# Macaron block with a selective scan: norms, transposes and the projection to delta moved at the joints of stages

## The diff under test

- At the end of a feed-forward (from the second on) and of a gate stage, VectorE keeps two or three parts of the last duo back, does the residual sum (`add_acc`) and, where it was not prepared, the norm of the next stage, and then the parts it kept.
- Transposes of the prepared stages behind a feed-forward or gate stage (now also those of `("m", 2)`, `(2, 0)` and `(1, 3)`) stand in TensorE's queue ahead of the last output matmuls of the stage before. The norm that a gate stage prepares moves from its first tile to its fourth.
- Behind the convolution of chunks 1 to 3, VectorE does no part ahead of the sums of the dt/B/C norm, and two parts instead of four ahead of `x_low`; ScalarE copies `xT` between the two halves of a decay. In a feed-forward that is prepared, two parts stand ahead of `x_low` instead of four.
- For chunks 0 and 3, whose scans begin at the head of the stage (`alone`), all eight projections to delta are done at once in the four banks of `dA` and `st`, and ScalarE does the eight softplus in one visit. TensorE waits ahead of chunk 3's for the end of the scans of chunk 2. The loads of B and C are issued after the first half of `finish_mamba` instead of after the second, for all chunks.

```diff
--- before.py
+++ after.py
...
 NEXT = {("m", 0): (1, 1), ("m", 1): (1, 2), (1, 2): ("g", 0), ("g", 0): ("m", 2), ("m", 2): (2, 0), (2, 0): ("g", 1), ("g", 1): (1, 3), ("m", 3): (2, 1), (2, 1): ("g", 2), (2, 2): ("g", 3)}
 PREPARED = list(NEXT.values())
-EARLY = [n for n in PREPARED if n[0] == "g"]
+EARLY = [b for a, b in NEXT.items() if a[0] != "m"]
 TAIL = {b: a[1] for a, b in zip(STAGES, STAGES[1:]) if a[0] == "m"}
...
 NORM_AT = DT - 3
+NORM_OUT = 3
 OPENS = {stage: "head" if STARTS[stage] == PER_CHUNK * c else "tiles" for stage, c in TAIL.items()}
...
+def alone(c):
+    return "head" in [OPENS[stage] for stage in TAIL if TAIL[stage] == c]
 def place(d):
...
         tp = [g[:, :, :].rearrange("p a t -> p (a t)") for g in gu]
         wi = [[a[:, 0:T], a[:, T:2 * T]] for a in acc]
         dt_p = [wi[1], wi[0]] * 2
+        dt_idle = [[a[:, s, :] for s in range(2)] for a in (dA[0], dA[1], st[:, 0, :, :], st[:, 1, :, :])]
         x_in_s = [sem(f"x_loaded{c}") for c in range(NC)]
...
                 late = behind(("g", c)) if behind(("g", c)) not in PREPARED else None
                 duos(before)
                 for n in range(DT):
-                    duos(tiles[n], {0: nxt, DT - 1: late}.get(n))
+                    duos(tiles[n], {NORM_OUT: nxt, DT - 1: late}.get(n))
             schedule(ffn, mamba, out)
...
                 d = decayed[0]
                 c, p, jj, h = place(d)
                 if s == 0 and p == 0 and h == 0:
-                    act.wait_ge(mx_s, DT * c + 2 * jj + 2)
+                    act.wait_ge(mx_s, DT * (c + 1) if alone(c) else DT * c + 2 * jj + 2)
                 if d:
                     act.wait_ge(scan_s, 2 * d + s - 1)
                 for i in range(QN):
...
                             y_init(j - 3)
                     act.wait_ge(wx_s, c + 1)
                     nc.scalar.activation(ssq.rearrange("p a e -> p (a e)"), acc[1][:, 0:TT * SSM], ACT.Square).then_inc(sq_s, 1)
-                    duos(behind[0])
+                    decay(0)
+                    transposed(nxt)
+                    decay(1)
                     for j in (DT - 2, DT - 1):
                         y_init(j)
                 else:
...
                         nc.scalar.activation(ssm[:, tt, :], tp[tt][:, 0:SSM], ACT.Copy).then_inc(ssm_s, 1)
                     for j in range(DT // 2):
                         y_init(j)
-                transposed(nxt)
                 if not by_pe(c):
+                    transposed(nxt)
                     for j in range(DT // 2, DT):
                         y_init(j)
                 duos(behind[1])
...
                         act.wait_ge(bcst_s, 16 * c)
                         act.wait_ge(wdt_s, DT * c)
                     nc.scalar.activation(ssmT[:], acc[0][0:SSM, 0:T], ACT.Copy).then_inc(ssmT_s, 1)
-                for j in range(4 * half, 4 * half + 4):
+                for j in range(0, DT if half == 0 else 0) if alone(c) else range(4 * half, 4 * half + 4):
                     act.wait_ge(wdt_s, DT * c + j // 2 * 2 + 2)
-                    nc.scalar.activation(delta2[:, c % 2, j, :], dt_p[j // 2][j % 2], ACT.Softplus, bias=dtb_sb[:, j:j + 1]).then_inc(mx_s, 1)
-                if half:
+                    nc.scalar.activation(delta2[:, c % 2, j, :], (dt_idle if alone(c) else dt_p)[j // 2][j % 2], ACT.Softplus, bias=dtb_sb[:, j:j + 1]).then_inc(mx_s, 1)
+                if half == 0:
                     stored[0] += 1
                     load_bc()
...
                         act.wait_ge(gm_s, DT * c + n - 1)
                     nc.scalar.activation(tbuf[:, s, :], gu[s][:, 0, :], ACT.Tanh, scale=0.5).then_inc(gt_s, 1)
                     duos(tiles[n])
-                    if n == 1 and nxt:
+                    if n == NORM_OUT + 1 and nxt:
                         normed(nxt)
             schedule(ffn, mamba, out)
...
             def ffn(layer, c, nxt):
                 f = ffn_index(layer, c)
                 before, tiles = PLAN[layer, c]
-                if (layer, c) not in PREPARED:
+                if f == 0:
                     norm((layer, c))
                 if (layer, c) not in TAIL:
-                    parts(min(DUO * before, 2 * QN))
+                    ahead = min(DUO * before, QN if (layer, c) in PREPARED else 2 * QN)
+                    parts(ahead)
                     x_low(layer, c)
-                    parts(max(DUO * before - 2 * QN, 0))
+                    parts(DUO * before - ahead)
                 def a_part(it, s):
                     n = IT * f + 2 * it + s
...
                     parts(min(DUO * tiles[n], 1))
                     a_part(it, s)
                     h_part(it, s)
-                    parts(max(DUO * tiles[n] - 1, 0))
+                    rest = max(DUO * tiles[n] - 1, 0)
+                    kept = min(rest, 2) if n == IT - 1 else 0
+                    parts(rest - kept)
+                    return kept
                 if f == 0:
                     def gate_up_down(i):
...
                         half(n)
                 else:
                     for n in range(IT):
-                        half(n)
+                        kept = half(n)
                         if n == 0 and nxt:
                             norm(nxt)
                 add_acc(layer, c, 0.5 / (SH * SW))
+                if behind((layer, c)) and behind((layer, c)) not in PREPARED:
+                    norm(behind((layer, c)))
+                if f:
+                    parts(kept)
             def mamba(c, nxt):
                 before, tiles, behind = PLAN["m", c]
-                if ("m", c) not in PREPARED:
-                    norm(("m", c))
                 u = u2[:, c % 2, :, :]
                 if c % PER_BATCH == 0:
                     if c:
...
                 tail = DUO * behind[0]
-                parts(min(tail, 2))
                 dve.wait_ge(sq_s, TT + c)
                 nc.vector.tensor_reduce(gsum, ssq.rearrange("p a (g e) -> p a g e", e=N), AX_X, ALU.add).then_inc(gsum_s, 1)
                 dve.wait_ge(gsum_s, c + 1)
...
                 dve.wait_ge(ms0_s, c + 1)
                 for tt in range(TT):
                     nc.vector.tensor_scalar(ms[:, 0, tt:tt + 1], ms[:, 0, tt:tt + 1], 0.25 / R, RMS_EPS, ALU.mult, ALU.add).then_inc(ms_s, 1)
-                parts(min(max(tail - 2, 0), 2))
+                parts(min(tail, 2))
                 x_low(*nxt)
-                parts(max(tail - 4, 0))
+                parts(max(tail - 2, 0))
                 if not by_pe(c):
                     dve.wait_ge(ssm_s, TT)
                 dve.wait_ge(lnw_s, 1)
...
             def out(c, nxt):
                 before, tiles = PLAN["g", c]
-                if ("g", c) not in PREPARED:
-                    norm(("g", c))
                 y = y2[:, c % 2, :, :]
                 def gate(jj, s):
...
                 for n in range(DT):
                     gate(n // 2, n % 2)
                     final(n // 2, n % 2)
-                    duos(tiles[n])
-                    if n == 0 and nxt:
+                    kept = min(DUO * tiles[n], 3) if n == DT - 1 else 0
+                    parts(DUO * tiles[n] - kept)
+                    if n == NORM_OUT and nxt:
                         norm(nxt)
                 add_acc("g", c, 1.0)
+                if behind(("g", c)) not in PREPARED:
+                    norm(behind(("g", c)))
+                parts(kept)
             schedule(ffn, mamba, out)
...
                     pe.wait_ge(x_s, updates(kind, c) - TT)
                 m = STAGES.index((kind, c))
                 earlier = [s[1] for s in STAGES[:m] if s[0] == "m"]
-                if earlier:
+                if earlier and TAIL.get((kind, c)) == earlier[-1] and alone(earlier[-1]):
+                    pe.wait_ge(ssmT_s, earlier[-1] + 1)
+                elif earlier:
                     pe.wait_ge(mx_s, DT * (earlier[-1] + 1))
             def ffn(layer, c, nxt):
                 f = ffn_index(layer, c)
-                if (layer, c) not in TAIL:
+                if (layer, c) not in TAIL and (layer, c) not in EARLY:
                     transposes((layer, c))
                 pe.wait_ge(xlo_s, TT * (f + 1))
...
                     down(last - 1, 1, None)
                     gate_up(last, 1, None)
                     down(last, 0, None)
-                if behind((layer, c)) in EARLY:
-                    transposes(behind((layer, c)))
+                if nxt in EARLY:
+                    transposes(nxt)
                 down(last, 1, 2 * last + 2)
             def slice_in(stage, n):
...
                 return stream[:, n % STREAM, :]
             def mamba(c, nxt):
-                transposes(("m", c))
+                if ("m", c) not in EARLY:
+                    transposes(("m", c))
                 pe.wait_ge(xhi_s, TT * (STAGES.index(("m", c)) + 1))
                 acc_last = [s for s in STAGES[:STAGES.index(("m", c))] if s[0] != "m"]
                 pe.wait_ge(x_s, updates(*acc_last[-1]))
...
```

(16 more changed lines are left out.)

## The program it belongs to

```python
x = x + 0.5 * ffn(layernorm(x))
x = x + ssm(layernorm(x))
x = x + 0.5 * ffn(layernorm(x))

# ffn: I = 1792, int4 weights with a scale for each group of 128 inputs
intermediate = silu(x @ Wg.T) * (x @ Wu.T)
return intermediate @ Wd.T

# ssm: D = 1024, N = 16, R = 32
u, gate = split(x @ W_in.T)
u = silu(conv1d_causal(u, conv_w, K=4) + conv_b)
dt, B, C = split(u @ Wx.T, [R, R + N])          # each: rmsnorm with a weight
delta = softplus(dt @ Wdt.T + dt_bias)
state = exp(delta * A) * state + (delta * u) * B  # for each token in turn
y = (sum(state * C, over N) + u * D_param) * silu(gate)
return y @ W_out.T
```

## Where the time went without the edit

| | before |
|---|---|
| median of 3 runs | 981.48 us (981.12 to 984.94) |
| the profiled execution | 979.29 us, span 977.5 us |
| TensorE matmul busy | 817.1 us (84% of the span) |
| VectorE busy | 719.5 us (74%) |
| GpSimd busy | 674.5 us (69%) |
| ScalarE busy | 424.0 us (43%) |
| granted clock, mean | 0.925 |

### Its profile

The page is one execution under the profiler, slowest core; times in us unless marked ns, Lnnn a source line. Parts: engine busy times, 40 slices in busy tenths (PEclk is TensorE's granted clock), DMA queues, the critical chain, the costliest instruction groups (busy, mean ns, idle before and its releaser), DMA issues. The chain is left out here.

```text
span 977.5 us, 12715 instructions
## 1 busy us (share of the span) xinstructions
PE 817.1 (84%) x4296; PEld 566.4 (58%) x4296; DVE 719.5 (74%) x1298; ACT 424.0 (43%) x1018; POOL 674.5 (69%) x450
## 2 busy tenths in 40 slices
PE   2997878968799788878977799677798859998898
PEld 2664755647676555755655566465465536675575
DVE  5772518986789997879989899887499988953212
ACT  5421463436664443666444344566444434420100
POOL 3220019998789998969998899996599997930000
PEclk9998888979899987979998999898899989999799
DMA  9996320105210234410114301131201430014000
GB/s 305 332 273 208 87 71 18 44 0 162 56 44 1 66 97 130 119 65 1 44 62 144 94 4 44 27 95 54 86 1 44 122 115 1 1 44 108 1 1 22
DMA packets 45377, 78.02 MB, mean 80 GB/s; under 512 B 4448, under 2 KB 19040, under 8 KB 45312
## 3 DMA queue, kind: packets, MB, share of 16 engines
q1 hardware_dynamic: 40704, 60.43, 20.6%
q10 hardware_dynamic: 4608, 16.78, 5.1%
HBM read 72.87 MB, written 4.33 MB: 79 GB/s over the span
## 5 line engine op out<-in xcount | busy, mean ns | idle before, releaser
L404 POOL TENSOR_TENSOR scanbuf<-u,scanbuf 128x1024 f32<-128x1024 f32 x128 | 301.7, 2357 | 48.0 <-DVE st L836 26.3
L557 ACT ACTIVATE dA<-delta,a_sb 128x256 f32<-128x256 f32 x512 | 222.2, 469 | 231.9 <-DVE st L836 228.8
L1124 PE MATMUL acc<-wd,hT_f 128*128 128x512 f32 x448 | 223.1, 627 | 24.2 <-DVE hT_f L922 20.8
L1110 PE MATMUL gu<-xT_f,wg 128*128 128x256 f16 x1344 | 177.8, 286 | 37.3 <-DVE xT_f L813 25.0
L1110 PEld LDWEIGHTS gu<-xT_f,wg 128*128 128x128 f16 x1344 | 135.5, 102 | 111.4 <-issue 66.0
L836 DVE TENSOR_TENSOR_SCAN st<-dA,carry,scanbuf 128x256 f32<-128x256 f32 x256 | 175.9, 742 | 24.2 <-POOL scanbuf L404 14.4
L836 DVE TENSOR_TENSOR_SCAN st<-dA,scanbuf 128x256 f32<-128x256 f32 x256 | 160.5, 681 | 35.7 <-POOL scanbuf L404 17.5
L415 POOL TENSOR_TENSOR scanbuf<-scanbuf 128x512 f32<-128x512 f32 x128 | 162.4, 1269 | 17.5 <-DVE scanbuf L849 17.5
L1110 PE MATMUL gu<-xT_f,wu 128*128 128x256 f16 x1344 | 173.6, 281 | 0.0
L422 POOL TENSOR_TENSOR y<-y,scanbuf 128x512 f32<-128x512 f32 x128 | 162.5, 1269 | 10.9
L849 DVE TENSOR_TENSOR scanbuf<-st,scanbuf 128x1024 f32<-128x1024 f32 x128 | 156.7, 1224 | 5.1
(11 more groups left out here) (83 smaller groups left out, 653.4 us busy)
## 6 DMA issues: line engine op xcount, KB each, us to landing
stream<-in_wstream SPq DMA_DIRECT2D x96, 256.0 KB, 2.7
scanbuf<-bc_scratch ACTq DMA_DIRECT2D x32, 512.0 KB, 4.9
stream<-diag_scratch SPq DMA_DIRECT2D x24, 256.0 KB, 2.7
scanbuf<-in_gate_q SPq DMA_DIRECT2D x6, 512.0 KB, 5.6
scanbuf<-in_gate_s SPq DMA_DIRECT2D x6, 512.0 KB, 6.8
scanbuf<-in_up_q SPq DMA_DIRECT2D x6, 512.0 KB, 7.3
scanbuf<-in_up_s SPq DMA_DIRECT2D x6, 512.0 KB, 8.4
y<-in_down_q SPq DMA_DIRECT2D x12, 256.0 KB, 4.4
```

Of the source, the lines that this page charges most:

```text
L404: nc.gpsimd.tensor_tensor(wbuf[:, 2 * h:2 * h + 2, :, :], u2[:, c % 2, 2 * jj:2 * jj + 2, :].unsqueeze(2).to_broadcast([P, 2, QN, T]), bcr ...
L557: ins = nc.scalar.activation(dA[s][:, i, :], delta2[:, c % 2, 2 * jj + s, :], ACT.Exp, scale=a_sb[:, p, 2 * jj + s, QN * h + i:QN * h + i ...
L1110: ins = nc.tensor.matmul(gu[s][:, which, :], w[:, a, k, bass.ds(it * 256 + s * P, P)], xT16[:, b, k, :], start=(k == 0 and a == b), stop=( ...
L1124: ins = nc.tensor.matmul(acc[tt][:, :], hT[:, s, tt * P:(tt + 1) * P], tile(wd, it * 2 + s), start=starts, stop=ends)
```

## Timing with the edit

The edit cost 1.6% of the run time.

| | before | changed |
|---|---|---|
| median | 981.3 us (979.5 to 984.94, 4 runs) | 996.87 us (994.68 to 999.7, 4 runs) |
| ratio to before | | 1.0157 (95% interval 1.0127 to 1.0186) |
| profiled execution, its span | 979.29, 977.5 us | 999.70, 997.9 us |
| TensorE busy | 817.1 us | 833.2 us |
| granted clock, mean | 0.925 | 0.907 |

The kernel became 1.6% slower. The profiled execution is the slowest of the four, so the traces differ by 20.4 us where the medians differ by 15.6 us.

A forecast was written before the change was run, and what follows sets the result against it. It took the kernel as bound by TensorE and the scans on VectorE, GpSimd and ScalarE waiting for each other, with gains only at joints: 6.4, 6, 3 and 3 us sum to 18, two thirds is 12, giving 969.5 us (961 to 977).

The forecast's parts named there:

- three late norms: Where TensorE waits for xn: holding back part of a duo until after the residual sum gives 1 us each, 3 us.
- strongest other side: Chunk 3's projections wait for old scans; held parts delay GpSimd's scans, 1.5 us at ten joints: 985 us; slower has chance 0.04.
- two thirds of the gain: Whole sum: held parts must still be done and gain returns as next tile's wait, so 18 us is taken as 12.
- The earlier loads of B and C for chunks 0 and 3: Loads leave 3 us earlier in chunk 0 and a net 3.4 us in chunk 3, together 6.4 us.
- Fewer parts ahead of the low half: Behind input sides: two scans fewer and an earlier copy give 1.6 us at three joints, 1.4 at (1, 3): 6 us.
- The two further early transposes: At joints between stages: two more transposes done early give about 1.5 us each, 3 us.

## Review

### Why the prediction was wrong

**The main cause.** The change made the kernel 1.57% slower (996.87 us) because VectorE holds back the last two or three parts of a duo (one or two scans and the multiply by C) until behind the residual sum at the end of a stage. With only that taken out of the changed kernel it took 969.2 us, 1.4% faster than before; with only that put into the kernel before it took 996.1 us, 1.3% slower. Its cost inside the change is 2.9% (1.0157 less 0.9863 by the ratios), some 29 us.

**How it costs.** The held scans are what ScalarE and GpSimd wait for, and both have, behind that wait in their own queues, the next step of the joint that the holding was to hasten. Where the next norm is prepared, ScalarE's copy of `xT` stands behind a decay that needs the held scan: ahead of the first gate stage TensorE waited 1.05 us for that copy without the held parts and 3.36 us with them; ahead of the input side of chunk 2 the wait went from 4.61 to 7.40 us. With held parts at such joints alone the cost was 18 us. Where the norm is late, GpSimd's power of the variance stands behind a weighing of some 2.35 us that needs the held scan, and the wait for `xn` went from 6.54 us without held parts to 7.66 us ahead of the input side of chunk 1 and from 5.35 to 8.96 us ahead of the second feed-forward of chunk 2; with held parts there alone the cost was 9 us. The page "PSUM — Partial Sum Buffer" of the Trainium skill, section "Engine vs sequencer instructions", says that the queues of ScalarE, VectorE and GpSimd are strictly first in, first out. The trace agrees: the copy of `xT` with its source ready did not pass the waiting decay (ScalarE idle 4.34 us, then decay, then copy).

**Waits are only half of it.** Between the traces of the changed kernel and of the one with nothing held lie 30.3 us. TensorE's idle time is 14.6 us of them, and its busy time, for the same matmuls at a lower granted clock (0.907 against 0.927), 15.7 us. With the held parts put into the kernel before, the added idle time was much the same, 12.2 us, but the added busy time 5.7 us. So most of what they cost more inside the change than alone is TensorE's clock. Why it fell further there is not shown, and part of it differs from execution to execution (see the last section).

**The order of the other queues matters.** Putting ScalarE's and GpSimd's joint work ahead of the decays and weighings, with the parts still held, gave 982.2 us, half of the way back. The new order was not tried without held parts, so how much of this it gains by itself is open. The rest stayed, in part because the decays and scans themselves then came later and TensorE waited for the low half instead (5.45 us where it had been 1.42 us); of the 12.4 us between that trace and the one with nothing held, 4.1 us are idle time and 8.3 us are TensorE's busy time at a lower clock (0.918 against 0.927).

**Step by step.**
- Holding a part back was to give 1 us at each of three late norms, 3 us in all: this is the step that failed. It followed VectorE's queue, where the residual sum did start earlier than behind the parts, and not the two engines that need the part. It cost 9 us.
- The held parts at the six joints with a prepared norm had no term in the sum. They cost 18 us. The prediction had named a danger of this kind as its strongest other side, "each held part delays a scan that GpSimd then waits for", at 1.5 us at ten joints and 985 us in all, and gave slower a chance of 0.04. The delayed scan was the real case, at about 3 us for each of the nine joints that hold parts. What it did not name is that ScalarE's copy and GpSimd's power, steps of the joint itself, stand behind that wait. It could have been seen in the listing: in the gate stage ScalarE's code has its decays ahead of the copy.
- What parts held back cost was to come back as a wait of the next tile, and was priced by taking two thirds of the gain: wrong in kind. A factor on a gain cannot turn its sign.
- The earlier loads of B and C for chunks 0 and 3, forecast at 6.4 us: right in mechanism, and in size as far as the runs can tell. Alone they gave 8.9 us (ratio 0.9909), with an interval of 0.9875 to 0.9944, 5.5 to 12.3 us, in which the forecast lies. The loads left 3.6 and 4.3 us earlier, and the stages concerned shortened by 3.0 and 4.8 us. With everything else of the change but the held parts beside it, chunk 3 lost most of it again: TensorE waited 2.06 us for chunk 2's last scans, where the prediction had 1 us, and the stage shortened by 1.8 us instead of 4.8.
- Fewer parts ahead of the low half, forecast at 6 us: the wait for it fell from 25.0 to 17.9 us with nothing held, 7.1 us in all, and from 5.05 to 3.26 us behind the input side of chunk 3. That step was right as a wait.
- The two further early transposes, forecast at 3 us, were not tried alone. They are those of the input side of chunk 2 and of the first feed-forward of chunk 3; the transposes of `(2, 0)`, which the list of changes names beside them, stand in the input side ahead of it in both kernels. For the input side of chunk 2 the traces show no gain: with nothing held its transposes ran ahead of the last output matmuls, at 367.10 us, but the copy of `xT` stood in ScalarE's queue behind a decay that waited for a scan, and that scan behind the residual sum, so the copy began at 373.35 us and TensorE waited 4.61 us where it had been 3.98 us. It is the same oversight as with the held parts, on the same engine.
- All that is left beside the delta part gave 4.5 us together (0.9909 less 0.9863 by the ratios, uncertain by about as much), where 9 us had been forecast for the low half and the transposes. The transposes that bought nothing and the wait for chunk 2's scans are two reasons; how the remainder divides is not settled.

That the kernel with nothing held took 969.2 us, where 969.5 us had been forecast for the change, does not make the sum right: its terms were off on both sides, and that the two numbers meet is luck.

### What to carry to other kernels

Before a piece of work is moved behind a sum, a norm or a store, list who waits for it, and read what stands behind that wait in each of their queues; if it is the next step of the very path to be shortened, the move lengthens it. A joint between two stages is crossed by all engines in turn, so an order that is better on one of them has to be checked as a round trip, and filler work is safest ahead of a wait that cannot end yet: in this kernel the scans fitted, free of charge, into the time that VectorE otherwise idled for the last matmuls. Test the parts of a change alone: here the harmful one hid a gain of 1.4% in the others.

### What the runs showed of the hardware that was not expected

More than the idle time, TensorE's busy time grew: 16.1 of the 20.4 us between the traces of the changed kernel and the kernel before. A group of 12 matmuls right behind the wait for the low half took 2.74 us, and 12 such matmuls in a full stretch 1.47 us, the two levels of 1.2 and 2.4 GHz. Every variant with held parts had a lower mean granted clock in its trace (0.907 to 0.921) than the kernel before (0.925), the one with nothing held (0.927) and the one with the projections alone (0.930).

That one pause sets the clock of the matmuls behind it does not follow from these traces. In the 16 us around the joint ahead of the first gate stage, the granted clock was 0.79 in the changed kernel (333 to 349 us), 0.80 in the kernel before (329 to 345 us), where no wait for the copy is listed, and 1.00 with nothing held (324 to 340 us). All three had waited 2.90 us ahead of the transposes; right behind that the clock was 0.54 (335 to 337 us), 0.66 (331 to 333 us) and 1.00 (326 to 328 us). The page "TensorE: Matmul & The Clock Gate" of the Trainium skill, section "HAM oscillation — how this bites in real kernels", describes a kernel in which each wait for a DMA puts the engine back to the low level; at this joint two of three traces show a fall behind the wait and the third does not.

The clock also differs between executions of the same instructions. The changed kernel and the one with nothing held are the same program up to about 205 us, and at the first matmul behind the input side of chunk 0 their traces were already 2.05 us apart (0.85 against 1.00 from 100 to 110 us). So a difference of a few us between two traces can come from the clock alone.

A change of ScalarE's function table took 1.28 us each time, with no gap behind it before the first softplus (load at 132.15, softplus at 133.45 us). The Trainium skill's page "ScalarE: Activation LUTs", section "What ACT_TABLE_LOAD costs", gives about 1.28 us for the load, which the trace confirms, and a further 1.38 us for draining the engine, which does not show in this trace.
